# A chain of eight small transformer layers on eight cores: the first attention and feed-forward take whole fp32 operands instead of fp16 halves, several of their small steps are merged or put in another order, and TensorE multiplies zeros in the waits of the head

## The edit

- The products of the first attention (scores, mix of the context, gates) and of the first feed-forward (logits, base, LoRA), and the key and value products of the fourth attention, take fp32 operands whole: one matmul in place of three, with no high and low halves to be made of the context, the exponentials, the weighted context, the normed x and these weights. The weights of the first pair but the 8 columns of L1g, and those of L3k, L3v and L3q, are no longer split into halves.
- The sum of squares takes the epsilon in a further column of the operand; of the two halves one is squared on ScalarE and one on VectorE. The part of the gated sum that needs only the query is computed ahead (query_part), so that three operations in place of four stand behind each tanh, and the halves are weighed and combined one by one.
- The bias rows are loaded ahead of the first weights, and are split in two parts. The steps of the head are ordered anew in ORDER.
- TensorE multiplies zeros ahead of ten steps of the head (FILLERS): 128x512 fp16 products, 11 before the first transposes, 2 before the scores, 4 before the mix, and so on. The tile of zeros is written by VectorE first of all.

```diff
@@ -87,9 +88,10 @@
 LOADS += [("L2q", "L2q"), ("L3k", "L3r"), ("L3gate", "L3up"), ("L2o", "L3d")]
 QUERY_LOAD, WHOLE_LOAD = EARLY_LOADS, len(LOADS) - 1
+SPLIT_FROM = {"L0x": "L1g", "L3k": "L3r"}
 PIECES = []
 for _l, (_a, _z) in enumerate(LOADS):
-    _c, _end = AT[_a][0], min(AT[_z][0] + AT[_z][1], SPLIT_COLS)
+    _c, _end = AT[SPLIT_FROM.get(_a, _a)][0], min(AT[_z][0] + AT[_z][1], SPLIT_COLS)
     while _c < _end:
...
-WHOLE_TURNS = ("a2", "f2", "a3")
+WHOLE_TURNS = ("a0", "f0", "a2", "f2", "a3")
...
-    o = [("norm", "a0"), ("ctx_turned", 0), ("norm_end", "a0"), ("scan", 0)] + turn("a0") + [("ctx_one", 0), ("scores0", 0), ("rec_turned", 0)]
-    o += [("norm", "c")] + both("leaky") + both("square0") + [("piece", 0), ("piece_low", 0), ("exp_scale", 0)]
-    o += [("gates_x", 0), ("bias", 0), ("bias_low", 0)] + both("exp0") + both("mix0") + [("gates_bias", 0), ("norm_end", "c")]
-    o += [("gate_tanh", 0), ("rec", 0), ("piece", 1), ("piece", 2), ("piece", 3)] + both("weigh0")
-    o += both("turn_w0") + both("gates0") + [("turn_c", 0), ("bias_low", 1), ("piece_low", 1)]
-
-    o += both("combine0") + [("norm", "f0"), ("piece", 4)] + [("w1", e) for e in range(EARLY_EXPERTS)] + [("piece_low", 2), ("w1_low", 0), ("norm_end", "f0"), ("piece_low", 3)] + turn("f0")
-    o += [("turn_c_low", 0), ("logits0", 0), ("base_x", 0), ("route", "0"), ("piece", 5), ("w1", EARLY_EXPERTS), ("lora_scale", 0), ("w1_low", 1)] + both("lora") + both("base0") + [("gelu_table", 0)]
+    o = [("norm", "a0"), ("ctx_turned", 0), ("norm_end", "a0")] + turn("a0") + [("gate_tanh", 0), ("norm", "c"), ("scan", 0), ("scores0", 0), ("rec_turned", 0)]
+    o += both("leaky") + both("square0") + [("bias", 0), ("exp_scale", 0), ("gates_x", 0)] + both("exp0") + [("query_part", 0), ("bias_low", 0)]
+    o += both("mix0") + [("gates_bias", 0), ("norm_end", "c"), ("rec", 0), ("bias", 1)] + both("weigh0") + both("turn_w0") + [("bias_low", 1), ("piece", 0), ("piece", 1)]
+    o += both("gates0") + [("turn_c", 0)] + both("combine0")
+    o += [("norm", "f0"), ("piece", 2)] + [("w1", e) for e in range(EARLY_EXPERTS)] + [("piece_low", 0), ("piece_low", 1), ("norm_end", "f0"), ("piece_low", 2)] + turn("f0")
+    o += [("turn_c_low", 0), ("logits0", 0), ("base_x", 0), ("route", "0"), ("piece", 3), ("piece", 4), ("w1", EARLY_EXPERTS), ("lora_scale", 0), ("w1_low", 0)] + both("lora") + both("base0") + [("gelu_table", 0)]
     o += [("k", 0), ("k", 1)] + both("add_base0") + [("norm", "a1"), ("k", 2), ("norm_end", "a1")]
-    o += [("norm", "f1"), ("k_low", 0), ("k", 3), ("norm_end", "f1")] + turn("f1")
-    o += [("h", 0), ("h", 1), ("k_low", 1), ("k_low", 2), ("h", 2), ("logits1", 0), ("k_low", 3), ("w1_low", 2), ("route", "1"), ("w1_low", 3), ("piece_low", 4), ("piece_low", 5)]
-
-
-    fill = [range(6 + 2 * e, min(8 + 2 * e, len(PIECES))) for e in range(E)]
+    o += [("norm", "f1"), ("w1_low", 1), ("k", 3), ("norm_end", "f1")] + turn("f1")
+    o += [("h", 0), ("h", 1), ("k_low", 0), ("k_low", 1), ("k_low", 2), ("h", 2), ("logits1", 0), ("k_low", 3), ("w1_low", 2), ("route", "1"), ("w1_low", 3), ("piece_low", 3), ("piece_low", 4)]
+
+
...
-FILLERS = {("turn", ("f2", 0)): [(3, None, 0)], ("turn", ("f2", 1)): [(3, None, 0)], ("turn_h", 0): [(7, "u2_used", TT), (7, "fp4_scaled", 2 * TT)], ("turn", ("a3", 0)): [(4, None, 0)],
+FILLERS = {("turn", ("a0", 0)): [(11, None, 0)], ("scores0", 0): [(2, None, 0)], ("mix0", 0): [(4, None, 0)],
+            ("turn", ("f0", 0)): [(6, None, 0), (6, "var_ready", norm_no("f0"))], ("logits0", 0): [(2, None, 0)], ("lora", 0): [(6, None, 0)],
+            ("turn", ("f1", 0)): [(9, None, 0)], ("h", 0): [(2, None, 0)],
+            ("turn", ("f2", 0)): [(3, None, 0)], ("turn", ("f2", 1)): [(3, None, 0)], ("turn_h", 0): [(7, "u2_used", TT), (7, "fp4_scaled", 2 * TT)], ("turn", ("a3", 0)): [(4, None, 0)],
...
+        LEAK, EXP0 = sb("leaky_eps", [P, TT, T + 1], F32), sb("exp0", [P, TT, T + 1], F32)
+        SQUARE = sb("squares", [P, T], F32)
...
             sp.dma_start(CTX_T[:, :], dram["ctx_turned"]).then_inc(EV["ctxT_loaded"], 16)
-            sp.dma_start(CTX[:, :], dram["ctx"]).then_inc(EV["ctx_loaded"], 16)
+            sp.dma_start(CTX[:, :, 0:D], dram["ctx"].rearrange("p (t d) -> p t d", d=D)).then_inc(EV["ctx_loaded"], 16)
             sp.dma_start(VEC[:, :], dram["vectors"]).then_inc(EV["vec_loaded"], 16)
+            sp.dma_start(BROW[:, :], dram["bias_rows"]).then_inc(EV["bias_loaded"], 16)
             load(0)
-            sp.dma_start(BROW[:, :], dram["bias_rows"]).then_inc(EV["bias_loaded"], 16)
             sp.wait_ge(EV["rows_zeroed"], 2)
-            sp.dma_start(SEL[0:BIAS_K, :], dram["expert_rows"]).then_inc(EV["bias_loaded"], 16)
+            sp.dma_start(SEL[0:BIAS_K, :], dram["expert_rows"]).then_inc(EV["rows_loaded"], 16)
             for l in range(1, EARLY_LOADS):
                 load(l)
...
+            g.memset(CTX[:, :, D:D + 1], 1.0)
             for e in range(E):
                 g.memset(IOTA[:, e:e + 1], float(e))
...
-                        .then_inc(EV["ctx_one_low"], 1)
         @block.scalar
...
                     a.activation(KV[:, :], CTX_T[:, :], ACT.Square).then_inc(EV["kv_ready"], 1)
-                if step == "ctx_one":
-                    act.wait_ge(EV["ctx_loaded"], 16)
-                    a.copy(C1H[:, :, 0:D], CTX[:, :].rearrange("p (t d) -> p t d", d=D)).then_inc(EV["ctx_one_high"], 1)
                 if step == "gate_tanh":
                     act.wait_ge(EV["vec_loaded"], 16)
                     a.activation(GATE[:, :], VEC[:, GATES_AT:GATES_AT + 8], ACT.Tanh).then_inc(EV["gate_tanh"], 1)
                 if step == "bias":
...
                     act.wait_ge(EV["rows_zeroed"], 2)
-                    a.copy(BIAS[0:BIAS_K, :], BROW[:, :]).then_inc(EV["bias_high"], 1)
+                    c = slice(0, 2 * D) if k == 0 else slice(2 * D, BIAS_COLS)
+                    a.copy(BIAS[0:BIAS_K, c], BROW[:, c]).then_inc(EV["bias_high"], 1)
                 if step == "rec":
...
-                    a.activation(LEAK[:, k, :], b[:, 0:T], ACT.Copy, scale=0.1).then_inc(EV["tenth_ready"], 1)
-                if step == "square0":
-
-                    act.wait_ge(EV["leaky_ready"], k + 1)
-                    a.activation(EXP0[:, k, :], LEAK[:, k, :], ACT.Square, accum_out=SM[:, 0, k:k + 1]).then_inc(EV["square_sum"], 1)
+                    a.activation(LEAK[:, k, 0:T], b[:, 0:T], ACT.Copy, scale=0.1).then_inc(EV["tenth_ready"], 1)
+                if step == "square0" and k == 0:
+
+                    act.wait_ge(EV["constants"], 2)
+                    act.wait_ge(EV["leaky_ready"], 1)
+                    a.activation(EXP0[:, 0, :], LEAK[:, 0, :], ACT.Square, accum_out=SM[:, 2, 0:1]).then_inc(EV["square_sum"], 1)
                 if step == "exp0":
                     act.wait_ge(EV["exp_scale"], 1)
-                    a.activation(EXP0[:, k, :], LEAK[:, k, :], ACT.Exp, scale=SM[:, 3, k:k + 1]).then_inc(EV["exp0_ready"], 1)
+                    a.activation(EXP0[:, k, 0:T], LEAK[:, k, 0:T], ACT.Exp, scale=SM[:, 3, k:k + 1]).then_inc(EV["exp0_ready"], 1)
                 if step == "turn_w0":
-                    high(("turn_w0", k), col(WTH, k), "wT_high")
+                    high(("turn_w0", k), col(WTF, k), "wT_ready")
                 if step == "gates0":
                     b = until_filled(act, "gates0", k)
                     a.activation(col(TMP, k), b[:, 0:D], ACT.Tanh)
-                    a.activation(col(TMP2, k), b[:, D:2 * D], ACT.Tanh, scale=0.5).then_inc(EV["gates0_tanh"], 1)
+                    a.activation(col(TMP2, k), b[:, D:2 * D], ACT.Tanh, scale=-0.5).then_inc(EV["gates0_tanh"], 1)
                 if step == "route" and k == "0":
                     act.wait_ge(EV["route_diff"], 1)
...
                 if step == "v_high":
                     h = k % 2 * (H2 // 2)
...
             X_READY = {"f2": "proj_added", "a3": "down2_added", "f3": "out3_added"}
             x_at = [0, 0]
...
             for step, k in ORDER:
-                if step == "ctx_turned":
-                    dve.wait_ge(EV["ctxT_high"], 1)
...
+                    dve.wait_ge(EV["bias_high"], k + 1)
                     r = slice(BIAS_LO, BIAS_K)
                     c = slice(0, 2 * D) if k == 0 else slice(2 * D, BIAS_COLS)
...
+                    V.tensor_tensor(LEAK[:, k, 0:T], bank("scores0", k)[:, 0:T], LEAK[:, k, 0:T], ALU.max).then_inc(EV["leaky_ready"], 1)
                 if step == "square0" and k == 1:
-                    dve.wait_ge(EV["square_sum"], TT)
-                    V.tensor_scalar(SM[:, 2, :], SM[:, 0, :], 1e-8, None, ALU.add).then_inc(EV["square_eps"], 1)
+                    dve.wait_ge(EV["leaky_ready"], 2)
+                    V.tensor_tensor_reduce(SQUARE[:, :], LEAK[:, 1, 0:T], LEAK[:, 1, 0:T], 1.0, ROOT_EPS0 * ROOT_EPS0, ALU.mult, ALU.add, accum_out=SM[:, 2, 1:2])\
+                        .then_inc(EV["square_sum"], 1)
```

(142 more changed lines are left out.)

26 lines of the change are left out of this document (6 added, 20 removed).

## The program it belongs to

```python
def l0_attention(query, context, W_lin, b_lin, W_gate, b_gate, smooth):   # query = layernorm(x)
    attn = leaky_relu(einsum('bsd,bqd->bsq', context, query), negative_slope=0.1)
    attn = attn / (sqrt(sum(attn * attn, axis=2) + EPS) + EPS)
    a = softmax(swapaxes(attn, 1, 2) * smooth, axis=2)
    cat = concatenate([query, einsum('bqs,bsd->bqd', a, context)], axis=2)
    h = tanh(cat @ W_lin + b_lin)
    g = sigmoid(cat @ W_gate + b_gate)
    return query * g + h * (1.0 - g)

def l0_feed_forward(x, weight, bias, lora_A, lora_B, gate_w, gate_b):      # x = layernorm(x)
    base = x @ weight.T + bias
    gates, at = top_2_softmax(x @ gate_w.T + gate_b)
    delta = lora_B[at] @ (lora_A @ x)                                      # for the two chosen experts
    return base + 2.0 * sum(gates * delta)
...
x = x + tanh(g_xattn[0]) * l0_attention(layernorm(x), ctx, ...)
x = x + tanh(g_ffn[0]) * l0_feed_forward(layernorm(x), ...)
x = x + tanh(g_xattn[1]) * (layernorm(x) * scan(0.9 * r + ctx * ctx))
x = x + tanh(g_ffn[1]) * experts1(layernorm(x))        # 8 experts, 128 -> 512 -> 128, gelu, top 2
... # attention 2 (16 heads), fp4 feed-forward 2, attention 3, experts 3
```

## The kernel as it stood

| | |
|---|---|
| time, median of 3 runs | 128.29 us (128.19 to 128.38) |
| profiled execution: its own time | 128.37 us |
| span of the slowest core (core 6), first to last instruction | 126.6 us |
| spans of the eight cores | 125.6 to 126.6 us |
| busy share of the span: PE, DVE, ACT, POOL | 78%, 82%, 63%, 13% |
| mean granted TensorE clock of the cores | 0.998 to 1.000 |
| chain that ended last, by engine | PE 49%, DVE 30%, ACT 7%, issue 7%, DMA 3% |
| PE and DVE busy in the first 35 us | 17.2 us, 26.3 us |
| PE and DVE busy from 35 to 50 us | 15.0 us, 14.8 us |

### Its profile

How to read it: one execution, slowest core, us unless ns; L and a number is a source line. 1 busy time by engine, 2 the same in 40 slices (tenths; PEclk the granted TensorE clock), 3 DMA queues, 4 the chain that set the end, 5 groups by cost and what they waited for, 6 DMA issues and landing times.

```text
span 126.6 us, 2782 instructions; the slowest of 8 cores (125.6 to 126.6 us)
## 1 busy us (share of the span) xinstructions
PE 98.2 (78%) x985; PEld 75.8 (60%) x985; DVE 103.4 (82%) x331; ACT 79.3 (63%) x178; POOL 16.4 (13%) x42
## 2 busy tenths in 40 slices
PE   0072880659599999999997877979888978788992
PEld 0041540527399999999765767969764436354581
DVE  3576779988799999996677889999888995767981
ACT  4248749275589866492389799998373571373550
POOL 6242002002220000000300000000012002204900
PEclk9999999999999999999999999999999999999999
DMA  2799999999500000000000000000000000000001
GB/s 89 118 279 280 305 321 320 316 335 320 214 0 0 0 5 0 0 0 8 0 0 0 5 0 5 0 5 0 0 5 3 0 0 0 3 0 0 5 0 41
DMA packets 3281, 9.44 MB, mean 75 GB/s; under 512 B 500, under 2 KB 1268, under 8 KB 3268
## 3 DMA queue, kind: packets, MB, share of 16 engines
q1 hardware_dynamic: 3268, 9.26, 24.2%
HBM read 9.13 MB, written 0.13 MB: 73 GB/s over the span
## 4 chain that ended last, share of the span: by engine, by line
PE 49%; DVE 30%; issue 7%; ACT 7%; DMA 3%; POOL 1%; SPq 0%; DVEq 0%; ACTq 0%
PE bank L1334 9%; PE bank L1191 6%; PE bank L1193 5%; PE bank L1192 5%; PE bank L1205 5%; DVE experts L1079 3%; DVE experts L1083 3%; PE bank L1344 3%; DMA ctx_turned<-ctx_turned_dram 3%; PE bank L1371 2%; PE bank L1215 2%; PE bank L1399 2%; DVE weights_lo L911 2%; PE bank L1355 2%; DVE stats L768 2%
## 5 line engine op out<-in xcount | busy, mean ns | idle before, releaser
L656 ACT ACTIVATE hidden<-bank,vectors 128x256 f32<-128x256 f32 x32 | 12.3, 484 | 5.9 <-PE bank L1193 5.9
L1205 PE MATMUL bank<-identity,normed 128*128 128x128 f32 x14 | 4.2, 343 | 11.3 <-DVE normed L901 10.9
L1334 PE MATMUL bank<-experts,hidden 128*128 128x128 f32 x96 | 12.4, 278 | 0.0
L1334 PEld LDWEIGHTS bank<-experts,hidden 128*128 128x128 f32 x96 | 11.7, 192 | 0.1
L550 POOL TENSOR_TENSOR tail_rstd<-tail_var_eps,minus_half 128x2 f32<-128x2 f32 x6 | 4.1, 696 | 49.7 <-DVE tail_var_eps L872 49.7
L1205 PEld LDWEIGHTS bank<-identity,normed 128*128 128x128 f32 x14 | 2.1, 151 | 13.6 <-issue 6.5
L1083 DVE TENSOR_TENSOR experts<-experts 128x1024 f16<-128x1024 f32 (+1 forms) x9 | 9.7, 1100 | 0.6 <-ACT experts L687 0.6
L1215 PE MATMUL bank<-zeros 128*128 128x512 f16 x37 | 9.5, 379 | 0.3 <-DVE fp_hidden L803 0.3
L1191 PE MATMUL bank<-qT_hi,experts_in_hi 128*128 128x256 f16 x32 | 8.7, 273 | 0.7 <-DVE qT_lo L760 0.7
L680 ACT ACTIVATE experts<-bank 128x512 f32<-128x512 f32 x16 | 8.7, 602 | 0.3 <-PE bank L1371 0.2
L1193 PE MATMUL bank<-qT_lo,experts_in_hi 128*128 128x256 f16 x32 | 8.7, 273 | 0.0
(11 more groups left out here) (278 smaller groups left out, 315.3 us busy)
## 6 DMA issues: line engine op xcount, KB each, us to landing
experts<-experts_dram SPq DMA_DIRECT2D x8, 512.0 KB, 13.3
weights_stage<-weights_dram SPq DMA_DIRECT2D x3, 512.0 KB, 8.6
weights_stage<-weights_dram SPq DMA_DIRECT2D x1, 832.0 KB, 20.4
weights_stage<-weights_dram SPq DMA_DIRECT2D x1, 640.0 KB, 18.8
fp_weight_rows<-fp_rows_dram SPq DMA_DIRECT2D x1, 576.0 KB, 18.2
weights_stage<-weights_dram SPq DMA_DIRECT2D x1, 424.0 KB, 5.8
weights_stage<-weights_dram SPq DMA_DIRECT2D x1, 196.0 KB, 19.0
bias_rows<-bias_rows_dram SPq DMA_DIRECT2D x1, 131.2 KB
```

Source lines behind the costliest of these rows:

```text
L656: z = a.activation(HF[:, k % NH, i * T:(i + 1) * T], b[:, i * T:(i + 1) * T], ACT.Gelu, bias=VEC[:, m:m + 1], scale=1.0)
L1205: i = nc.tensor.transpose(b[0:rows, n * P:(n + 1) * P], src, IDENT[:, :])
L1334: mm(col(b, j), HF[:, u, h:h + P], w2(k, m), start=m == 0, stop=False)
```

## Expected

The prediction took a chain of small dependent steps to bound the first 34 us, with TensorE and VectorE nearly full behind. Gains of 6.1 us less 1.0 gave 5.1 us, so 123.2 us, between 121.9 and 125.3.

## Timing with the edit

Faster: a run takes 2.2% less time than it did.

The kernel takes 125.35 us in the median (125.28 to 125.41) where the kernel before took 128.24 us; a fourth execution, in which two cores ran at a lower clock, took 135.83 us and is left out. The ratio is 0.9777, with a 95% interval of 0.9757 to 0.9797. That is 2.9 us faster. 5.1 us were forecast, and 125.35 lies just above the stated range.

A forecast was written before the change was run, and what follows sets the result against it.

The forecast's parts named there:

- What the stage behind does: From 35 us on: TensorE busy 5.00 us of 5, VectorE 4.86, almost the same work after, so the head's gain arrives nearly whole.
- The steps taken off the chain, 5.4 us for the attention: Attention in the head: pieces of the chain of waits, from the context's high half to the shorter combination, counted as gains.
- high half of the context, low half of the normed x: Start of the head: the first no longer holds up the first normed x, 0.5 us; the second goes, 0.5.
- split of the gate weights, second square: Between sum of squares and exponential: split gone, second square off ScalarE, no separate epsilon step, 1.3 us.
- split exponentials, mix: Head: exponentials no longer split, and the mix goes from two splits and twelve products to four products, 1.3 us.
- low half of the weighted context; bias and weight split: Ahead of the combination: the low half goes, 0.4 us; the bias split and a weight split on VectorE, 1.0.
- combination: Head, attention: a shorter combination gives 0.4 us.
- The feed-forward, booked at 0.7 us: Feed-forward of the head: low halves of normed x and LoRA go, with faster products around them, 0.7 us.
- The rate of TensorE: Chain's fp32 products: longer than fp16, next to nothing if zeros hold the faster rate, otherwise 0.2 us each for about five.
- a term of 0.7: The feed-forward's gain in the head, 0.7 us, which included faster products.
- New waits: Head: 1.0 us taken off for longer fp32 products and new waits on weight splits that crowd a shorter head.
- The other side: Zero products end late, expert splits come late, the full stage behind gives the gain back: 128.8 us; slower 0.03.

## Review

### Why the prediction was wrong: the direction held, the sum did not

**The main cause of the 2.9 us.** It is TensorE's rate in the head together with the shorter steps, and neither alone. With the zero products of the head taken out, the kernel took 127.85 us, 0.4 us under the kernel before; with nothing but those zero products put into the old kernel it took 127.89 us, 0.3 us under it; both together took 125.35 us, 2.9 us under it. At the end of the head, the first expert product, in medians of the cores: 33.97 us before; 32.89 us with the shorter steps alone; 32.06 us with the zeros alone on the two cores that kept the faster rate (32.01 to 34.16 us over all eight); 30.39 us with both. So at a kept rate the zeros gave some 1.9 us and the shorter steps some 1.7 us of the head. No run parts the shorter steps further (whole operands, merged steps, new order, earlier bias rows). The zeros and the shorter steps need each other for two reasons. A whole fp32 product is longer than three fp16 ones by a third at the same rate (0.44 against 0.33 us for 256 columns), so that at the slower rate it eats what the missing splits gave: the two scores held the chain for 2.06 us there, where the six fp16 products of the old kernel held it for 1.46 us. And in the old kernel TensorE still waited 2.56 us for the split of the gate weights, behind the zeros; on six of eight cores the granted clock then fell to its lower level for a while, on two it did not after the same wait, and the slowest core makes the time. In the kernel after the products of the scores already follow each other at the faster rate (0.22 us each pass of 256 columns, two passes to a product), and the granted clock reads 1.00 to the end of the head on every core. The Trainium skill, FP8 and Floating Point Precision, section TensorE Precision Notes, says that true FP32 takes 4 passes through the array; the rows agree, with 0.44 us for an fp32 product of 256 columns and 0.11 for an fp16 one.

**What the stage behind does.** Said: TensorE full behind 35 us with almost the same work, so the head's gain reaches the end nearly whole. It held for the larger part: 3.58 us at the end of the head, 3.1 us at the end of the span. The 0.5 us lost is not the stage taking back an earlier start. With the zeros alone in the old kernel two cores ended the head 1.9 us earlier and every core still took 92.0 to 92.2 us from there, as before; with the shorter steps and no zeros in the head every core took 92.5 to 92.7 us, as in the kernel after. So it comes with the changed steps themselves. A quarter of a microsecond is the key and value products of the fourth attention, which the change made whole fp32 products (1.05 us in place of 0.77) in a stretch where TensorE was full; the other quarter is a stop of TensorE within the first expert products, at 33.59 to 33.95 us, whose cause stays open.

**The steps taken off the chain, 5.4 us for the attention.** This is the step that failed. The prediction took pieces of the chain of waits and let each come off in full. On the slowest core, up to the statistics behind the combination, it gave 3.3 us (20.40 to 17.11), and even that holds the faster products:

| stretch of the chain | before to after | gained | booked |
|---|---|---|---|
| to the first leaky step (high half of the context, low half of the normed x) | 8.52 to 7.70 us | 0.8 | 1.0 |
| leaky step to exponentials (split of the gate weights, second square) | 3.57 to 3.13 us | 0.4 | 1.3 |
| exponentials to the weighing (split exponentials, mix) | 3.21 to 1.60 us | 1.6 | 1.3 |
| weighing to combination (low half of the weighted context; bias and weight split) | 3.09 to 2.76 us | 0.3 | 1.4 |
| combination | 2.01 to 1.92 us | 0.1 | 0.4 |

Two stretches make up nearly all of the miss. In the one ahead of the combination, the split of the bias rows and a weight split stood on the chain with 1.1 us and were booked at 1.0; cut short in the old kernel they gave 0.2 us, as ScalarE's second tanh ended only 0.15 us before the combination began (with the splits cut short VectorE then sat idle for 0.82 us, waiting for it). Between the leaky step and the exponentials, the square root on GpSimd ran beside the split of the gate weights until 11.52 us, and that split ended only 0.26 us behind it. The shorter combination has three dependent operations for each half, one half after the other, against eight interleaved ones before, so fewer operations took about as long; with its halves interleaved it took 1.47 us. The feed-forward, booked at 0.7 us, gave 0.65 (its input statistics to those of the next norm: 8.42 to 7.77 us).

**The rate of TensorE.** The prediction booked the slower rate as a risk of 0.2 us for each of about five products, 1.0 us in sum, and the faster rate as a gain only inside a term of 0.7. Without the zeros in the head the same kernel took 2.5 us more. No other part that a run took out weighed as much, and it was given the least place.

**New waits.** 1.0 us was taken off, for the rate and for weight splits crowding a shorter head. Such splits did come onto the chain: two of ScalarE with 0.60 us ahead of its tanh (14.14 us, while the gate product had begun at 13.73), and 1.55 us of them behind the routing. No run takes them out, so what they cost is not shown; the second group cost little, as TensorE began to turn the LoRA operand at 23.05 us and ScalarE took it up at 23.38. Other waits had not been named. The eleventh zero product ended 0.6 us after the first normed x was there on the slowest core, and at about the same time as it on others; with nine the kernel was 0.2 to 0.35 us faster. In the fourth norm the change put a subtraction with two SBUF operands beside GpSimd's power step, which took 1.07 us in place of 0.70; put back, it gave 0.34 us. The scan held up VectorE's part of the first leaky step by 0.4 us (ready at 8.08, begun at 8.50 us). With these three mended and the combination interleaved the time was 124.3 us, which the range would have held. The likeliest time, 123.2 us, was not reached by that either: on the slowest core the load of the first weights, which ended at 9.44 us, with the product and the zeros behind it, had become the chain.

**The other side.** The prediction's way to a slower kernel was that the zeros would end later than the operands they bridge, and that the full stage behind would give the gain back. The first came true on some cores; the second did not, as the 0.5 us lost there does not depend on how early the head ends. Neither was near to turning the sign.

### What to carry to other kernels

A piece of the chain of waits is worth only its distance to the next path: before it is booked, look up in the timeline what the engine behind it would have waited for otherwise (here the tanh, which ended 0.15 us before a piece of 1.1 us). Where a change brings both slower products and zero products, price every product on the chain at both rates, read the rate of the old kernel from the durations of its products, and expect the two parts to depend on each other. Count zero products to end before their operand is there on the slowest core, at the slower rate, and see what VectorE runs beside a GpSimd step on the chain.

### What the runs showed of the hardware

The same program kept the faster rate on some cores and lost it on others in one execution: with the zeros in the old kernel the mean granted clock was 1.000 on cores 1 and 4 and 0.973 and 0.972 on cores 6 and 7, and their spans 124.1 to 124.2 and 126.1 to 126.2 us. The column of the granted clock does not always tell the rate: in the kernel before it reads 1.00 over the first 31 us, yet the products of 128x256 fp16 at 8 us follow each other by 0.21 us, and by 0.11 us at 34.5 us. The durations decide. The timeline of TensorE of the kernel before:

```profile
8.06 0.42 PE L1193 MATMUL bank<-qT_lo,ctxT_hi 128*128 128x256 f16 x1
8.28 0.42 PE L1191 MATMUL bank<-qT_hi,ctxT_hi 128*128 128x256 f16 x1
```
